# A decoder kernel whose quantizer and softmax use fewer VectorE operations: rounding terms by AND-OR, scales moved into products, maxima written negated

**Profiler page.** One profiled execution on the slowest core, in us unless ns is written; L12 is line 12 of the kernel. 1 busy time (PEld: TensorE's weight loads), 2 busy tenths in 40 slices (PEclk: granted clock), 3 DMA queues, 4 the chain that ended last, 5 costly groups with the idle time before them and its releaser, 6 DMA issues.

```text
span 947.7 us, 29761 instructions
## 1 busy us (share of the span) xinstructions
PE 842.9 (89%) x11910; PEld 664.1 (70%) x11910; DVE 766.7 (81%) x1917; ACT 635.5 (67%) x2507; POOL 301.6 (32%) x554
## 2 busy tenths in 40 slices
PE   5566789999999999999999999999999999998864
PEld 4344567777777777778787787777777877766642
DVE  7887596979798888989797989889898989877452
ACT  2434549586868777795968686877869596846541
POOL 1121222334333334233333333333423333322221
PEclk8797999999999999999999999999999999999986
DMA  9300003010001000000000000000001000000000
GB/s 327 131 6 7 8 2 115 2 27 8 27 8 20 15 11 19 11 24 7 27 8 27 9 26 9 14 15 15 20 1 34 10 8 10 8 7 7 7 2 11
DMA packets 24442, 24.88 MB, mean 26 GB/s; under 512 B 2304, under 2 KB 22640, under 8 KB 24176
## 3 DMA queue, kind: packets, MB, share of 16 engines
q1 hardware_dynamic: 24304, 22.98, 7.5%
HBM read 18.80 MB, written 2.10 MB: 22 GB/s over the span
## 4 chain that ended last, share of the span: by engine, by line
PE 46%; ACT 26%; DVE 21%; issue 4%; POOL 2%; DMA 1%; DVEq 0%; SPq 0%; POOLq 0%
PE bank L1300 23%; PE s_tile L1300 17%; ACT prob L789 15%; DVE peak L1064 4%; PE bank L1510 3%; ACT k_ L822 3%; PE bank L1421 2%; DVE ma_ L1208 2%; DVE rope_ L1056 2%; ACT x_ L837 2%; ACT k_ L883 1%; DVE stats L1006 1%; ACT ffn_ L845 1%; ACT xt_ L873 1%; DMA q_<-in_c_attn 1%
## 5 line engine op out<-in xcount | busy, mean ns | idle before, releaser
L789 ACT ACTIVATE prob<-s_tile,low 128x128 f32<-128x128 f32 x768 | 271.9, 407 | 23.7 <-DVE low L1069 23.7
L789 ACT ACTIVATION_READ_ACCUMULATOR prob<-s_tile,low 128x1 f32 x768 | 190.5, 248 | 0.0
L654 POOL TENSOR_TENSOR var_eps<-mean_var,rsq 128x1 f32<-128x1 f32 x144 | 32.6, 226 | 348.2 <-DVE mean_var L1008 348.2
L1064 DVE TENSOR_REDUCE peak<-s_tile 128x4 f32<-128x512 f32 x192 | 122.7, 681 | 21.2 <-PE s_tile L1300 21.1
L728 ACT ACTIVATE probT<-bank 128x512 f32<-128x512 f32 x192 | 99.4, 615 | 27.3 <-PE bank L1510 27.3
L656 POOL TENSOR_TENSOR rstd<-var_eps,rsq 128x1 f32<-128x1 f32 x144 | 85.7, 595 | 11.3
L837 ACT ACTIVATE x_<-y_,shift,rstd 128x256 f32<-128x256 f32 x64 | 39.2, 612 | 61.8 <-POOL shift L662 61.8
L1300 PE MATMUL bank<-w_gu,xt_ 128*128 128x352 f32 x256 | 78.4, 459 | 0.6 <-ACT xt_ L728 0.6
L1510 PEld LDWEIGHTS bank<-cst,prob 32*128 32x128 f32 x3072 | 54.3, 139 | 28.8 <-issue 13.1
L728 ACT ACTIVATE xt_<-bank 128x256 f32<-128x256 f32 x64 | 24.5, 383 | 71.5 <-PE bank L1421 71.3
L644 POOL TENSOR_TENSOR xb_<-x_,rowt 128x256 f32<-128x256 f32 x80 | 58.0, 730 | 36.9 <-ACT x_ L837 36.0
(11 more groups left out here) (206 smaller groups left out, 1960.2 us busy)
## 6 DMA issues: line engine op xcount, KB each, us to landing
xtin<-in_xT SPq DMA_DIRECT2D x16, 128.0 KB, 2.2
next_<-in_x SPq DMA_DIRECT2D x16, 128.0 KB, 6.4
ct_<-in_ctxT SPq DMA_DIRECT2D x16, 128.0 KB, 5.7
w<-in_w SPq DMA_DIRECT2D x2, 1024.0 KB, 7.9
out<-x_ SPq DMA_DIRECT2D x16, 128.0 KB, 1.7
next_<-x_ SPq DMA_DIRECT2D x16, 127.0 KB
rowt<-in_rows SPq DMA_DIRECT2D x1, 1664.0 KB, 9.0
w<-in_gate_up SPq DMA_DIRECT2D x2, 512.0 KB, 6.5
```

The costliest lines, as they stand in the source:

```text
L654: pool.tensor_tensor(var_eps[:, b:b + 1], mean_var[:, b, 1:2], rsq[:, 0:1], ALU.add) .then_inc(eps_in, 1)
L789: ins = act.activation(prob[:, r, c * P:(c + 1) * P], bank[r][:, c * P:(c + 1) * P], ACT.Exp, scale=SCALES[layer], bias=low[:, b, at0:at0 ...
L1064: dve.tensor_reduce(peak[:, b, 4 * r:4 * r + 4], rows4(src[:, :]), AX_X, ALU.max)\
```

**Starting point.**

- time, median of 3 runs: 949.45 us (949.14 to 950.41)
- profiled execution, its own time: 949.62 us
- span of the profile: 947.7 us
- TensorE products busy: 842.9 us (89%)
- VectorE busy: 766.7 us (81%)
- ScalarE busy: 635.5 us (67%)
- GpSimd busy: 301.6 us (32%)
- chain that ended last: PE 46%, ACT 26%, DVE 21%, issue 4%

**Reference program.**

```python
def fp4_quant_dequant(x):                      # blocks of 16; the grid's largest value is 6
    xb = x.reshape(shape[:-1] + (shape[-1] // BLOCK, BLOCK))
    scale = jnp.max(jnp.abs(xb), axis=-1, keepdims=True) / 6.0
    scale = jnp.maximum(scale, jnp.float32(1e-12))
    xn = xb / scale
    idx = jnp.searchsorted(_MID, jnp.abs(xn))
    q = _GRID[idx] * jnp.sign(xn) * scale
    return q.reshape(shape)

def _mx_quantize(t, eps=1e-30):                # blocks of 32; the grid's largest value is 7.5
    scales = jnp.maximum(jnp.max(jnp.abs(blocks), axis=-1) / FP6_E2M3_MAX, eps)
    q = _nearest_on_grid(blocks / scales[..., None], _GRID)
    return (q, scales)

att = jax.nn.softmax(scores * scale, axis=-1)  # 16 heads, 128 x 128 scores, in three attentions
```

**Change tried.** The maxima are written negated straight into `low`, so the array `peak` and the scaling of each bank are gone; the softmax factor goes into conversions of queries or keys that ScalarE does anyway, and the mask's constant follows it. In the quantizer the scale is kept negative, the shrink factor goes into the product, and one operation with AND and OR makes the power of two, already lifted to the rounding term's range. The two level operations become `max(term, magic) - value`, each once. The order of stages and the banks are as before. Two small setup operations prepare the scaled bias and the scaled row mask.

```diff
-EXPONENT = 0x7F800000
+OCTAVE = 0x40800000
-FP4 = dict(block=16, top=6.0, least=1e-12, magic=1.5 * 2.0 ** 22, shrink=BELOW)
-FP6 = dict(block=32, top=7.5, least=1e-30, magic=1.5 * 2.0 ** 20, shrink=1.0)
+FP4 = dict(block=16, top=6.0, least=1e-12, lift=0x0B400000, magic=1.5 * 2.0 ** 22, shrink=BELOW)
+FP6 = dict(block=32, top=7.5, least=1e-30, lift=0x0A400000, magic=1.5 * 2.0 ** 20, shrink=1.0)
-QSTEPS = dict(scaling=4, powers=3, levels=2)
-W_STEPS, R_STEPS = 7, 3
+QSTEPS = dict(scaling=3, powers=2, levels=2)
+W_STEPS, R_STEPS = 5, 3
...
-                emptied(act.activation(q_[:, b, :, :], rows4(src[:, :]), ACT.Identity, bias=col["wqkb"]), i,
+                emptied(act.activation(q_[:, b, :, :], rows4(src[:, :]), ACT.Identity, scale=SCALES["l0"], bias=q_bias[:, :]), i,
...
-                                             ACT.Exp, scale=SCALES[layer], bias=low[:, b, at0:at0 + 1],
+                                             ACT.Exp, bias=low[:, b, at0:at0 + 1],
...
-                                             scale=col["rowmask"][:, e:e + 1], bias=bias[:, e, m:m + 1])
+                                             scale=scaled_mask[:, e:e + 1], bias=bias[:, e, m:m + 1])
...
+                step("q_bias", dve.tensor_scalar(q_bias[:, :], col["wqkb"], SCALES["l0"], None, ALU.mult))
+                step("scaled_mask", dve.tensor_scalar(scaled_mask[:, :], col["rowmask"], HD ** -0.5, None, ALU.mult))
...
-                link(dve.tensor_scalar(scale, top, 1.0 / kind["top"], kind["least"], ALU.mult, ALU.max))
+                link(dve.tensor_scalar(scale, top, -1.0 / kind["top"], -kind["least"], ALU.mult, ALU.min))
                 link(dve.reciprocal(inv, scale))
-                link(dve.tensor_scalar(inv, inv, kind["shrink"], None, ALU.mult))
 
             def powers(src, to, power, n, kind, h, at0, link):
 
                 inv = q_inv[:, h, at0:at0 + n // kind["block"]]
-                link(dve.tensor_tensor(blocked(to, kind), blocked(src, kind), long(inv, kind["block"]), ALU.mult))
-                link(dve.tensor_scalar(power.bitcast(I32), to.bitcast(I32), EXPONENT, None, ALU.bitwise_and))
-                link(dve.tensor_scalar(power, power, 1.0, kind["magic"], ALU.max, ALU.mult))
+                link(dve.scalar_tensor_tensor(out=blocked(to, kind), in0=blocked(src, kind), scalar=kind["shrink"],
+                                              in1=long(inv, kind["block"]), op0=ALU.mult, op1=ALU.mult))
+                link(dve.tensor_scalar(power.bitcast(I32), to.bitcast(I32), OCTAVE, kind["lift"],
+                                       ALU.bitwise_and, ALU.bitwise_or))
+
+            def from_term(to, power, kind):
+
+                return dve.scalar_tensor_tensor(out=to, in0=power, scalar=kind["magic"], in1=to,
+                                                op0=ALU.max, op1=ALU.subtract)
...
-                    for n, op in enumerate((ALU.add, ALU.subtract)):
-                        dve.tensor_tensor(src, src, w_powers[:, m % 2, 0:src.shape[1]], op).then_inc(rounded_w, 1)
+                    for n in range(2):
+                        from_term(src, w_powers[:, m % 2, 0:src.shape[1]], kind).then_inc(rounded_w, 1)
...
-                    dve.tensor_reduce(peak[:, b, 4 * r:4 * r + 4], rows4(src[:, :]), AX_X, ALU.max)\
-                        .then_inc(peaked, 1)
-
-                def take(i, b, r, n):
-                    dve.wait_ge(peaked, at("DVE", i, SCORES, stage, b, 2, n))
-                    dve.tensor_scalar(low[:, b, 4 * r:4 * r + 4], peak[:, b, 4 * r:4 * r + 4],
-                                      -SCALES[layer], None, ALU.mult).then_inc(lowered, 1)
-
-                def f(i, b):
-                    pair = BANK_ORDER[first:first + 2]
-                    for r in pair:
-                        top(i, b, r)
-                    for n, r in enumerate(pair):
-                        take(i, b, r, n)
+                    dve.tensor_reduce(low[:, b, 4 * r:4 * r + 4], rows4(src[:, :]), AX_X, ALU.max, negate=True)\
+                        .then_inc(lowered, 1)
+
+                def f(i, b):
+                    for r in BANK_ORDER[first:first + 2]:
+                        top(i, b, r)
...
-                    link(dve.tensor_tensor(to(b), to(b), power(b), ALU.add))
-                    link(dve.tensor_tensor(to(b), to(b), power(b), ALU.subtract))
+                    link(from_term(to(b), power(b), kind))
+                    link(from_term(to(b), power(b), kind))
...
-                                  -1e9 / SCALES["x1"], ALU.is_equal, ALU.mult).then_inc(masked, 1)
+                                  -1e9, ALU.is_equal, ALU.mult).then_inc(masked, 1)
```

More of the change, by code:

```diff
@@ L108 @@
 )
+MOVED = dict(
+)
 BANKS = {"p_g": 7, "p_qk0": 5, "p_qk1": 6, "p_v": 5, "l0_project.qk": 5, "l0_v.v": 4, "l0_lat.s0": 0,
@@ L174 @@
 POWERED = ["f0_scale", "h_scale", "f1_scale"]
-QSTEPS = dict(scaling=4, powers=3, levels=2)
-W_STEPS, R_STEPS = 7, 3
-SETUP_STEPS = ["g_blk", "lat_swap", "k2_bias", "l1k_mb0", "l1k_mb1", "x1q_mb0", "x1q_mb1", "x1v_wide", "v_bias",
+QSTEPS = dict(scaling=3, powers=2, levels=2)
+W_STEPS, R_STEPS = 5, 3
+SETUP_STEPS = ["g_blk", "lat_swap", "k2_bias", "q_bias", "scaled_mask", "l1k_mb0", "l1k_mb1", "x1q_mb0", "x1q_mb1", "x1v_wide", "v_bias",
                "v_wide0", "v_wide1", "l1pb"]
@@ L361, in decoder_kernel @@
         ma_ = sb("ma_", [P, 4, 512])
-        peak = sb("peak", [P, GROUP, HEADS])
         low = sb("low", [P, GROUP, HEADS])
+        q_bias, scaled_mask = sb("q_bias", [P, 1]), sb("scaled_mask", [P, 2])
         inv_sum = sb("inv_sum", [P, GROUP, HEADS])
@@ L466, in decoder_kernel @@
         lat_set, q_done, k_done = sem("lat_set"), sem("q_done"), sem("k_done")
-        peaked, lowered, inverse = sem("peaked"), sem("lowered"), sem("inverse")
+        lowered, inverse = sem("lowered"), sem("inverse")
         parted, varied, eps_in = sem("parted"), sem("varied"), sem("eps_in")
@@ L929, in make_columns @@
                 step("k2_bias", dve.tensor_scalar(k2_bias[:, :], col["l1k2b"], 0.5 * 0.02 * HD ** -0.5, None, ALU.mult))
+                step("q_bias", dve.tensor_scalar(q_bias[:, :], col["wqkb"], SCALES["l0"], None, ALU.mult))
+                step("scaled_mask", dve.tensor_scalar(scaled_mask[:, :], col["rowmask"], HD ** -0.5, None, ALU.mult))
                 for name, dst, src in (("l1k_mb", l1k_mb, col["l1kb"]), ("x1q_mb", x1q_mb, col["x1qb"])):
                     for e in range(2):
-                        step(f"{name}{e}", dve.tensor_scalar(dst[:, e, :], src, col["rowmask"][:, e:e + 1], None, ALU.mult))
+                        step(f"{name}{e}", dve.tensor_scalar(dst[:, e, :], src, col["rowmask"][:, e:e + 1], HD ** -0.5,
+                                                                 ALU.mult, ALU.mult))
                 step("x1v_wide", dve.tensor_tensor(x1v_wide, wide(ones, 2), long(col["x1vb"], P), ALU.mult))
@@ L981, in f @@
                 def f(i, b):
-                    m, src, block_ = list(PIECES).index(name), sources[name], (FP6 if name == "last" else FP4)["block"]
+                    m, src, kind = list(PIECES).index(name), sources[name], FP6 if name == "last" else FP4
+                    block_ = kind["block"]
                     dve.wait_ge(quant_w, W_STEPS * (m + 1))
-                    for n, op in enumerate((ALU.add, ALU.subtract)):
-                        dve.tensor_tensor(src, src, w_powers[:, m % 2, 0:src.shape[1]], op).then_inc(rounded_w, 1)
+                    for n in range(2):
+                        from_term(src, w_powers[:, m % 2, 0:src.shape[1]], kind).then_inc(rounded_w, 1)
                         dve.wait_ge(rounded_w, R_STEPS * m + n + 1)
@@ L1158, in level_stage @@
             def level_stage(name):
-                _, to, power, _, _, _ = QUANTIZED[name]
+                _, to, power, _, kind, _ = QUANTIZED[name]
                 def f(i, b):
```

**Estimate beforehand.** The prediction took TensorE, not VectorE, to set the steady period. Gains of 8.5 us in 14 steady tiles, 4 us in the start and 3 us in the end sum to 15.5 us, giving 934 us, range 923 to 942 us.

**Effect.** The edit saved 1.2% of the run time.

The changed kernel takes 938.46 us (median of 4 runs, 936.64 to 940.67) beside 949.82 us before (4 runs). The ratio is 0.988 (95% interval 0.9855 to 0.9909), so the kernel is 11.4 us, or 1.2%, faster, clear of the noise. The profiled execution took 940.67 us, the slowest of the four, with a span of 938.9 us.

What follows compares the result with a forecast made beforehand.

Steps and rivals of the forecast that it cites:

- The mechanism: Steady tiles: TensorE, not VectorE, sets the period; earlier exponentials close TensorE's waits, at most 1.86 us a tile to win.
- The work itself: VectorE, each tile: removed scalings, power-of-two operations and small products save between 3 and 4 us of about 45 us.
- The steady term: 14 steady tiles: TensorE's waits behind the softmax close, 0.6 us a tile, 8.5 us in all.
- both waits of TensorE: TensorE behind the softmax: waits for the residual on VectorE (0.39 us) and exponentials on ScalarE (0.22 us) both close.
- The early start of the exponentials: Softmax: the first exponential needs one maximum instead of two and a scaling, so starts about 0.85 us earlier.
- The start: Before the steady tiles: VectorE, with weight rounding queued, is busy 49.44 of 65 us; latency counts fully, 4 us won.
- The end: After the steady tiles: TensorE is busy 47.00 of 71.7 us; latency counts fully, 3 us won.
- The risk that was named: VectorE's negated maximum at twice 681 ns adds 8.2 us a tile; kernel about 965 us; chance of slower 0.03.

**Why the prediction was right, and where its terms were off.**

The time was forecast at 934 us (923 to 942) as a gain of 8.5 us in the steady tiles, 4 us in the start and 3 us in the end. It is 938.46 us: 11.4 of 15.5 us. The mechanism held, and all three sizes were too large. The gains in the start and the end had been put down without rows that add up to them; that the sum still reached the range is partly luck.

**The main cause.** The kernel is faster mainly because the exponentials of the softmaxes start earlier and TensorE no longer waits behind them. The tile period, the time from one tile to the next, fell from 51.47 to 51.09 us. With the softmax part of the change alone the period is 51.09 us, with the quantizer part alone 51.50 us. Over the 14 tiles between start and end the two traces differ by 6.2 us, of 8.8 us in all; over the same 14 tiles the softmax part alone gains 5.6 us and the quantizer part alone 1.0 us. Of the rest 1.0 us lies in the start and 1.6 us in the end.

**Most of the removed work changes nothing.** The forecast said that VectorE does not set the period and that its saved time counts only where TensorE waits. That held: VectorE's busy time fell by 49.2 us and the span by 8.8 us. The quantizer part alone takes 12.8 us of VectorE's work out of eight tiles, and the eight tiles take no less time (412.03 beside 411.77 us). The work itself was put at 3 to 4 us a tile; 2.8 us went.

**The steady term, 0.6 us a tile forecast, 0.45 us measured over the 14 tiles and 0.38 us in the steady middle.** The step that failed was to let both waits of TensorE that show behind the second attention close, 0.22 us for the exponentials and 0.39 us for the residual. The first closed, but for 0.05 us. The second stayed, to the hundredth: that wait is a round trip, not a backlog. In the trace before:

```profile
520.18 1.03 PE L1300 MATMUL bank<-w_x,x_yt 128*128 128x256 f32 x4
...
520.86 0.29 DVE L1069 TENSOR_SCALAR low<-peak 128x4 f32<-128x4 f32 x2
...
521.24 0.42 DVE L1019 TENSOR_TENSOR y_<-bank,xb_ 128x256 f32<-128x256 f32 x1
```

The products whose result the residual reads end at 521.21 us, VectorE's addition starts at 521.24 us and takes 0.42 us, and the next product follows at 521.82 us. VectorE's operation before had ended at 521.15 us, so no queue stood in front of the addition and removing work could not help. In its place a smaller wait closed that the forecast did not list: ScalarE's copy behind the first attention's exponentials came late for TensorE, by 0.12 us at one tile of the trace before and 0.17 us a tile with the quantizer part alone, and does not now.

**The early start of the exponentials was read as 0.85 us for every softmax,** one maximum where it had been two and a scaling. The second attention alone takes the bank of the first maximum first. There the exponentials moved up by 0.34 us, from 3.02 to 2.68 us behind the mask products (516.14 us before, 511.55 us now). The first maximum is there at about 513.85 us (begun at 513.17 us, 681 ns long), but ScalarE is still at the copy in front of them:

```profile
513.97 0.38 ACT L731 ACTIVATE xt_<-bank 128x256 f32<-128x256 f32 x1
514.23 0.37 ACT L792 ACTIVATE prob<-s_tile,low 128x128 f32<-128x128 f32 x1
```

With the first exponentials made to wait for both maxima, the period rose to 51.24 us: the early start is worth 0.15 us a tile, and 0.23 us are left for the removed scalings. In the first attention ScalarE takes the second bank first and began only 0.15 us earlier; the order of the exponentials, which the change keeps, stands in the kernel before and was not read.

**The start, 4 us forecast, 1.0 us in the profile.** The step was that VectorE, which rounds the weights, holds the start. Before, its rounding led the chain from 17.6 to 27.4 us. Afterwards TensorE leads it there: twelve small products ahead took 2.70 us (from 15.22 us) where they had taken 1.46 us (from 15.00 us), and the first tile's score products began at 34.51 us where they had begun at 33.75 us, later in spite of the shorter rounding. Why the twelve took longer stays open. Behind that, TensorE's granted clock was 0.59 on the mean from 40 to 60 us, so mostly its lower level (1.2 of 2.4 GHz), after 20 us in which it was busy for 13.9 us; in the trace before it was 0.73. In the run in which the exponentials wait for both maxima, with the same work in its start but timed later, the clock was 0.78 there, and the third tile's mask products came at 101.87 us instead of 104.65 us, 3.8 us ahead of before. So these traces put the term anywhere from 1.0 to 3.8 us. What the change itself shortens on that chain is the quantizer of 704 columns: 5.70 us before, 4.91 us now.

**The end, 3 us forecast, 1.6 us in the profile.** Two quantizers on the chain there are 0.5 us shorter each, and the stretches with the late softmaxes some 2 us together. But one group of 24 products of the last tile ran longer, in the trace before and in the changed kernel's:

```profile
868.45 2.96 PE s_tile L1300 x24
```

```profile
860.21 4.59 PE s_tile L1307 x24
```

The granted clock was 1.00 in the first and 0.64 in the second, and that took back 1.6 us. That it alone kept the end from 3 us is not shown: with the exponentials made to wait for both maxima the same group took 2.96 us, and the end was 1.1 us shorter than before. The profiled execution was the slowest of the four; the traces differ by 8.8 us and the medians by 11.4 us.

**The risk that was named,** a negated maximum at twice the time, did not come: it takes 681 ns as the plain one does.

**What the new limit is.** With the mask products of the second attention left out, 0.44 us a tile less for TensorE, the period fell by only 0.12 us; then ScalarE's copies of the probabilities lead. TensorE's busy share of 97% in the steady stretch (395.97 of 408.73 us) thus did not mean that its work could be turned into time. The Trainium skill (Perfetto Trace Analysis, "Identifying the Most-Contended Engine") calls the busy share of matrix products no good measure of how close a kernel is to the chip's peak rate (roofline), because pipelined products look smaller in a trace. This run fits the warning; the reason given for it no run here tests.

What stays open is where all of the 5 us lie by which the quantizer part alone is timed faster. On the chain its steps are shorter by 0.8 us in the start and twice 0.5 us in the end; that is close to the 2.1 us by which the full change is ahead of the softmax part by their ratios, which are uncertain by about 2 us each.

**What to carry to other kernels.**

Count a removed operation only where the engine that leads waits for its result, and look at what ran just before that operation: if its engine was idle until the operand came, the wait is a round trip and shorter queues will not close it. Before crediting an early release, read in which order the waiting engine takes the pieces: here two of three softmaxes took the late piece first, and in the other the waiting engine was still at a copy. After closing a small wait, expect the next limit to stand close behind; here 0.44 us less work a tile on the leading engine shortened the period by 0.12 us.

**What the runs showed of the hardware that I had not expected.**

The granted clock of TensorE in the start differs between executions with the same work there. From 20 us on, the changed kernel and, timed later, the kernel whose exponentials wait for both maxima (length, busy times, clock, DMA):

```profile
20.00:40.00 20.00, 13.90 (x161) 10.65 (x159) 16.80 (x25) 5.97 (x22) 3.22 (x3) 0.88 0.56 213
40.00:60.00 20.00, 13.21 (x130) 10.28 (x131) 17.09 (x30) 9.64 (x35) 3.23 (x4) 0.59 0.03 8
```

```profile
20.00:40.00 20.00, 13.12 (x160) 9.98 (x159) 17.39 (x25) 6.74 (x26) 3.22 (x3) 0.97 0.58 221
40.00:60.00 20.00, 11.36 (x138) 8.91 (x138) 17.53 (x31) 10.35 (x34) 3.23 (x4) 0.78 0.03 8
```

The same group of 47 score products took 2.33 us in the first (from 34.51 us) and 1.62 us in the second (from 34.46 us), as the chains of the two show:

```profile
34.51 2.33 PE s_tile L1307 x47
```

```profile
34.46 1.62 PE s_tile L1307 x47
```

Up to these products the two executions were within 0.05 us; from there to the mask products of the third tile the difference grew to 2.8 us, most of it before 62.2 us, where the first had the lower clock.
